# An eight-stage transformer kernel on 8 cores: rounded activations transposed in fp32, casts and a table load moved, last FFN groups cut to 448 columns

## The chip, the cores and the metric

One Trainium2 chip, all 8 cores. Every core runs the same program on its own 128 rows (four sequences of 256 rows, two cores to a sequence). The metric is the device time of the slowest core in microseconds, the median over several runs. Nothing is exchanged between the cores.

## The reference

`x` is 4 x 256 x 256, `ctx` is 4 x 256 x 64, all fp32. Eight stages follow one another, each with a residual:

```
x = x + L0_xattn(ln(x), ctx)     # one head, normalised scores, softmax
x = x + L0_ffn(ln(x))            # 16 experts of 176 (top 4) + shared expert of 704
x = x + L1_xattn(ln(x), ctx)     # 16 heads, rotary
x = x + L1_ffn(ln(x))            # quantized: gate, up 256 -> 1024, down 1024 -> 256
x = x + L2_xattn(ctx, ln(x))     # learned adjacency, top 30% of each row
x = x + L2_ffn(ln(x))            # 8 experts of 16 (top 2)
x = x + L3_xattn(ln(x), ctx)     # 16 heads, rotary
x = x + L3_ffn(ln(x))            # 16 experts of 176 (top 4) + shared expert of 704
```

The two parts whose computation the change touches:

```
def _quant_act(x):
    s = jnp.max(jnp.abs(x), axis=-1, keepdims=True) / 127.0 + EPS
    xq = jnp.clip(jnp.round(x / s), -128.0, 127.0)
...
def _qlinear(x, w):
    wq, ws = _quant_weight(w)
    xq, xs = _quant_act(x)
    y = jnp.einsum('bsi,oi->bso', xq, wq)
    return y * xs * ws
gate = jax.nn.silu(_qlinear(x, w_gate))
up = _qlinear(x, w_up)
return _qlinear(gate * up, w_down)
```

and the two big FFNs, whose hidden width is 16 x 176 + 704 = 3520.

## The kernel before

Five engines run five hand-written instruction streams that meet on semaphores; no scheduler moves anything. The order of the `wait_ge` calls and instructions in each stream is the order of the work, so a wait holds all that is behind it on its engine. X (128 x 256) stays in SBUF, and each stage begins with its normalisation: `centre` subtracts the row mean, TensorE transposes the result, ACT squares it (`squares`, L1130), and POOL raises it to the power -1/2 (`power`, L1386). GpSimd (POOL) has two jobs only: these powers, and subtractions for the big FFNs. Its stream is in order too.

**The big FFNs** (`ffn`, f = 0 and 1). The hidden width is padded to 28 x 128 = 3584 and cut into 7 groups of 512 columns (`GW`); so group 6 holds 448 real columns and 64 of zeros. Gate and up of a group are computed as a split product: `high` (L1161) on ACT casts one 128 x 1024 half of the weights to fp32r, and POOL (L1368, L1375, L1377) and DVE (L912) subtract to get the low part. Then come 12 matmuls of 512 columns (L549), SiLU on ACT, the product with the expert's score on DVE (L926), 4 transposes (L559), a copy on ACT (L1236) and 4 matmuls down (L567). Groups (0,0) and (1,2) are not split. For f = 1 the high and low parts of groups 0 and 1 are made ahead, during the attention before it: `high(1,0,0)`, `high(1,0,1)`, `high(1,1,0)` and `high(1,1,1)` (group, then 0 for gate, 1 for up), each followed on POOL by `gate_low` (two instructions of 512 columns) or `up_low` (one of 1024).

**The attentions** (`attention`, l = 0 and 1) go over 8 pairs of heads in a software pipeline. A loop index t runs to PAIRS + 5 + l, and each engine does at t what is due for pairs t-1 to t-6. For l = 1 TensorE does `scores(t-2)` (L648), `narrow(t-1)` (L636, the queries), `transposes(t-4)` (L660), `weighted(t-5)` (L670), `output(t-6)` (L678). DVE does `largest(t-2)`, which is the row maximum out of PSUM (L985) and its scaling on two numbers a row (L990), then `norm(t-3)`, a reciprocal (L997) and a 128 x 256 scaling inside SBUF (L998) for each of the two heads, then `contexts` (L1006). ACT copies the query (L1267), does two exponentials (L1280), and copies the transposed probabilities (L1288). `keep_clock` (L428) is a matmul whose result nobody reads.

**Fuses.** Products of weights alone for the second attention (`fuse`, steps 0 to 19 of l = 1) are strewn into the stages before it: TensorE computes them, ACT copies them out (L1142 to L1152). `FUSE_LAST`, the last one, is four transposes (L473) and a copy.

**The quantized FFN** (`quantized`, stage 4). DVE centres x into `qt`, finds its maximum, divides by the scale and adds `RNE` = 1.5 x 2^23, which rounds to the nearest integer (L1045). It subtracts `RNE` again and writes bf16 (`XQ`, L1048); TensorE transposes the bf16 (L733), DVE copies out of PSUM (L1054), TensorE multiplies (L741). After SiLU and the product (L1060, L1064) the same is done on 1024 hidden columns in two halves: L1071 rounds, L1074 subtracts into bf16 (`hqb`), TensorE transposes (L750), ACT copies (L1336), TensorE multiplies down (L757), DVE adds to X (L1083). The identity for the bf16 transposes, `identb`, is a load of its own in the SP queue, 15th of the program.

The loads all go through SP's one queue, in a fixed order.

## Time and profile before

| what | value |
|---|---|
| median of 3 runs | 225.49 us (225.36 to 225.50) |
| the profiled execution | 225.06 us; span of its slowest core 223.5 us |
| spans of the 8 cores | 221.7 to 223.5 us |
| TensorE busy | 196.9 us, 88% of the span |
| VectorE, ScalarE, GpSimd busy | 138.4, 116.6, 54.9 us |
| loads | 41.5 MB, 186 GB/s over the span |

A busy TensorE is not one at its peak, since matmuls overlap and their ends are modelled. The difference of 1.6 us between the execution's own time and the span lies before the first and after the last instruction. All times below, unless another core is named, are of core 0, in microseconds from the start of its span.

### The profile page before, as it was taken

The page shows a single profiled execution, that of the slowest core. Times are in us where ns is not written, and L with a number is a line of the kernel's source. Part 1 is how long each engine was busy: PE and PEld are TensorE (multiplying, and loading weights), DVE is VectorE, ACT ScalarE, POOL GpSimd, SP SyncE. Part 2 cuts the span into 40 slices and gives each one's busy share as a digit, 9 for nine tenths or more (in the row PEclk, how much of TensorE's full clock was granted, in tenths as well). Part 3 has the DMA queues.
Part 4 walks back from the last instruction along what each step waited for, and adds up shares of the span by engine and source line. Part 5 has one row for each costly group of instructions (what it writes and reads, how often), then busy time and mean ns, then how long its engine had stood idle before and what let it go on. Part 6 is the DMA issues. An engine that isn't in the chain of part 4 may idle for free.

```text
span 223.5 us, 4485 instructions; the slowest of 8 cores (221.7 to 223.5 us)
## 1 busy us (share of the span) xinstructions
PE 196.9 (88%) x1291; PEld 141.7 (63%) x1291; DVE 138.4 (62%) x387; ACT 116.6 (52%) x263; POOL 54.9 (25%) x42
## 2 busy tenths in 40 slices
PE   0987988999999989999899678996997889899995
PEld 0654457787888767877566455653664557488884
DVE  2350699968451548798667766337778446967720
ACT  2134559576234555775563746546765517456220
POOL 1001487777000000000001001054322002937300
PEclk9999999999999999999999999999599999999999
DMA  5999999999999999998914360000504100083200
GB/s 89 301 309 336 326 315 348 329 330 302 354 324 339 326 348 321 325 235 182 291 41 173 95 283 3 0 0 0 192 1 116 76 0 0 1 259 120 94 0 23
DMA packets 8615, 41.94 MB, mean 188 GB/s; under 512 B 1104, under 2 KB 1936, under 8 KB 6416
## 3 DMA queue, kind: packets, MB, share of 16 engines
q1 hardware_dynamic: 8592, 41.66, 58.8%
q8 instruction: 11, 0.18, 0.3%
q14 instruction: 12, 0.10, 0.1%
HBM read 41.53 MB, written 0.13 MB: 186 GB/s over the span
## 4 chain that ended last, share of the span: by engine, by line
PE 54%; DVE 14%; DMA 11%; issue 8%; ACT 6%; SPq 4%; DVEq 1%; POOL 1%; ACTq 0%; POOLq 0%
PE banks L567 11%; DMA ringGU<-in_w 11%; PE banks L549 10%; PE banks L648 4%; PE banks L605 3%; PE banks L559 3%; PE banks L670 3%; PE banks L678 3%; PE banks L660 3%; DVE WORK L985 3%; ACT WORK L1280 2%; PE banks L456 2%; DVE WORK L998 2%; PE banks L617 2%; PE banks L527 2%
## 5 line engine op out<-in xcount | busy, mean ns | idle before, releaser
L549 PE MATMUL banks<-WGr,XTr 128*128 128x512 f32 x144 | 37.8, 411 | 0.7 <-POOL WGr L1368 0.6
L1368 POOL TENSOR_TENSOR WGr<-ringGU,WGr 128x1024 fp32r<-128x1024 f32 x12 | 29.4, 2446 | 10.6 <-ACT WGr L1161 10.6
L549 PEld LDWEIGHTS banks<-WGr,XTr 128*128 128x128 f32 x144 | 26.8, 188 | 7.8 <-issue 2.0
L1161 ACT CAST WGr<-ringGU 128x1024 fp32r<-128x1024 f32 x24 | 24.6, 1045 | 10.3 <-DMA ringGU<-in_w 5.2
L567 PE MATMUL banks<-ringD,WORK 128*128 128x256 f32 x112 | 26.2, 379 | 0.0
L1386 POOL TENSOR_TENSOR rstd<-vare,minus_half 128x1 f32<-128x1 f32 x9 | 5.2, 583 | 70.4 <-ACT twork L1130 45.9
L567 PEld LDWEIGHTS banks<-ringD,WORK 128*128 128x128 f32 x112 | 20.3, 190 | 2.3
L1377 POOL TENSOR_TENSOR WGr<-ringGU,WGr 128x512 fp32r<-128x512 f32 x12 | 17.4, 1449 | 15.6 <-ACT WGr L1161 10.8
L1280 ACT ACTIVATE WORK<-banks,WORK,rstd 128x256 f32<-128x256 f32 x32 | 17.8, 560 | 5.6 <-DVE WORK L990 4.9
L998 DVE TENSOR_SCALAR WORK<-WORK 128x256 f32<-128x256 f32 x32 | 17.0, 530 | 3.8 <-DVE WORK L997 0.5
L985 DVE TENSOR_REDUCE WORK<-banks 128x2 f32<-128x512 f32 x16 | 11.0, 690 | 10.4 <-PE banks L648 9.3
L926 DVE SCALAR_TENSOR_TENSOR WORK<-banks,score,WORK 128x176 f32<-128x176 f32 (+12 forms) x46 | 14.5, 372 | 4.6 <-PE banks L549 3.0
L912 DVE TENSOR_TENSOR WGr<-ringGU,WGr 128x512 fp32r<-128x512 f32 x10 | 13.8, 1378 | 3.0 <-ACT WGr L1161 3.0
L648 PE MATMUL banks<-keys,queries 64*128 64x256 f32 x64 | 12.3, 461 | 2.7 <-ACT queries L1267 1.6
L660 PE MATMUL banks<-ident,WORK 128*128 128x128 f32 x64 | 11.0, 298 | 3.3 <-DVE WORK L998 1.8
L1386 POOL TENSOR_TENSOR small<-vare,plus_half 128x1 f32<-128x1 f32 x1 | 0.5, 548 | 52.4 <-DVE vare L802 52.4
L1236 ACT COPY WORK<-banks 128x512 f32<-128x512 f32 x14 | 8.1, 582 | 8.4 <-PE banks L559 8.3
L660 PEld LDWEIGHTS banks<-ident,WORK 128*128 128x128 f32 x64 | 7.7, 151 | 6.1 <-issue 6.0
L678 PE MATMUL banks<-PF,WORK 128*128 128x256 f32 x32 | 11.1, 429 | 0.1
L670 PE MATMUL banks<-WORK,values 128*64 128x128 f32 x128 | 11.0, 294 | 0.0
L1288 ACT COPY WORK<-banks 128x512 f32<-128x512 f32 x16 | 9.4, 585 | 2.2 <-PE banks L660 2.0
L456 PE MATMUL banks<-rawB 128*64 128x256 f32 x64 | 9.4, 418 | 1.0 <-ACT rotated L1139 1.0
(230 smaller groups left out, 353.2 us busy)
## 6 DMA issues: line engine op xcount, KB each, us to landing
ringGU<-in_w SPq DMA_DIRECT2D x14, 1024.0 KB, 8.6
ringD<-in_w SPq DMA_DIRECT2D x14, 512.0 KB, 13.0
rawB<-in_B SPq DMA_DIRECT2D x4, 960.0 KB, 24.6
rawB<-in_B SPq DMA_DIRECT2D x4, 896.0 KB, 12.2
rawA<-in_A SPq DMA_DIRECT2D x4, 896.0 KB, 13.2
ringGU<-in_w1ffn SPq DMA_DIRECT2D x3, 1024.0 KB, 17.1
rawA<-in_Wq SPq DMA_DIRECT2D x4, 512.0 KB, 12.3
rawA<-in_Kq SPq DMA_DIRECT2D x4, 384.0 KB, 14.1
```

What stands on the lines that cost most here:

```text
L549: last = mm(bank[:, :], XTr[:, x, k, :], WGr[:, m % 2, y, w, k * GW:(k + 1) * GW], start=(k == 0 and x + y == 0), stop=(k == KD - 1 and x ...
L567: last = mm(PB[6][:, 0:D], HT[:, n % 2, q * P:(q + 1) * P], ringD[:, ring_slot(f, g), q * D:(q + 1) * D], start=(g == 0 and q == 0), stop= ...
L648: last = mm(score_banks(l, t)[:, e, :], Q2[own, n % 2, :], keys[own, :], start=True, stop=True)
L660: last = tr(PB[7][:, (k * 2 + e) * P:(k * 2 + e + 1) * P], expw(l, t)[:, e, k * P:(k + 1) * P], ident[:, :])
L670: last = mm(PB[5][e * C:(e + 1) * C, 0:P], values[:, k, :], PT[:, n % 2, k, e, :], start=(k == 0), stop=(k == LT - 1))
L678: mm(PB[6][:, 0:D], CCT[:, n % 2, :], PF[:, t, :], start=(t == 0), stop=(t == PAIRS - 1)).then_inc(sem("y_done"), 1)
L985: most = v.tensor_reduce(nmx[:, n % 2, :], score_banks(l, t), AX.X, ALU.max, negate=True)
L998: last = v.tensor_scalar(expw(l, t)[:, e, :], expw(l, t)[:, e, :], einv[:, n % 2, e:e + 1], None, ALU.mult)
L1161: sc.copy(WGr[:, m % 2, 0, w, :], ringGU[:, ring_slot(f, g), w * KD * GW:(w + 1) * KD * GW]).then_inc(sem(("gate_high", "up_high")[w]), 1)
L1280: sc.activation(expw(l, t)[:, e, :], score_banks(l, t)[:, e, :], ACT.Exp, bias=nmr[:, n % 2, e:e + 1], scale=rstd[:, 0:1], accum_out=esum[ ...
L1368: g_.tensor_tensor(WGr[:, m % 2, 1, 1, :], ringGU[:, ring_slot(f, g), o:2 * o], WGr[:, m % 2, 0, 1, :].bitcast(F32), ALU.subtract)\
L1377: g_.tensor_tensor(WGr[:, m % 2, 1, 0, GW:2 * GW], ringGU[:, ring_slot(f, g), GW:2 * GW], WGr[:, m % 2, 0, 0, GW:2 * GW].bitcast(F32), ALU ...
```

## The change

1. **Rounded activations are transposed as they are.** L1048 and L1074 (subtract and cast to bf16) go. TensorE transposes the fp32 values that still have `RNE` in them, by the fp32 identity. For x the minimum with 127 and the subtraction are done on the way out of PSUM by DVE (in place of the copy L1054); for the hidden values ACT's copy subtracts `RNE`, without a minimum. `identb` and its load go.
2. **The scale of x.** The division of the maximum by 127 is merged into the next instruction. For that POOL's power now takes (variance + 1e-5) x 1e-10, from a new tiny DVE instruction ahead of `qt`, and waits for that one.
3. `gkeep` and `ghalf` (two tiny DVE instructions) are computed before the hidden values instead of behind them.
4. **The table load** for Exp (`tables_for(ACT.Exp)`) moves from behind `fuse(1, FUSE_DOWN)` to behind the second of the five copies of `FUSE_HIDDEN`.
5. **Casts in the second attention.** `high(1, 0, 1)` moves from t = 2 to ahead of the loop. `SPLIT_AT` (4, 6) becomes (6, PAIRS + 3): `high(1, 1, 0)` moves from t = 4 to t = 6, `high(1, 1, 1)` from t = 6 to t = 11.
6. **`FUSE_LAST` on TensorE** moves from ahead of the wait for the transposed X to t = 1, behind `narrow(0)`, where it takes the place of the `keep_clock` of t = 1.
7. **448 columns.** Group 6 of both big FFNs computes 448 columns instead of 512: gate, up, SiLU, product, the last transposes (64 rows out) and the last matmul down (64 rows in).

```
-SPLIT_AT = (4, 6)
+SPLIT_AT = (6, PAIRS + 3)
...
+def width(g):
+
+    return min(GW, HIDDEN - g * GW)
...
-            load(identb[:, :].bitcast(U16), "identb", "late_loaded")
...
-                                last = mm(bank[:, :], XTr[:, x, k, :], WGr[:, m % 2, y, w, k * GW:(k + 1) * GW],
+                                last = mm(bank[:, 0:width(g)], XTr[:, x, k, :], WGr[:, m % 2, y, w, k * GW:k * GW + width(g)],
...
-                        last = tr(PB[4][:, q * P:(q + 1) * P], hid[:, n % 2, q * P:(q + 1) * P], ident[:, :])
+                        rows = min(P, width(g) - q * P)
+                        last = tr(PB[4][0:rows, q * P:(q + 1) * P], hid[:, n % 2, q * P:q * P + rows], ident[:, :])
...
-                else:
-                    fuse(1, FUSE_LAST)
                 pe.wait_ge(sem("centred_copied"), CENTRED.index(stage) + 1)
...
-                    if l == 1 and t in range(1, 4):
+                    if l == 1 and t == 1:
+                        fuse(1, FUSE_LAST)
+                    if l == 1 and t in range(2, 4):
                         keep_clock(WARM_FIRST_PAIRS, PB[5])
...
-                    last = tr(xqT[:, k * P:(k + 1) * P], XQ[:, k * P:(k + 1) * P], identb[:, :])
+                    last = tr(PB[0][:, k * P:(k + 1) * P], qt[:, k * P:(k + 1) * P], ident[:, :])
...
-                        last = tr(hT[:, c * P:(c + 1) * P], hqb[:, half * 512 + c * P:half * 512 + (c + 1) * P], identb[:, :])
+                        last = tr(PB[half][:, c * P:(c + 1) * P], hq2[:, half * 512 + c * P:half * 512 + (c + 1) * P], ident[:, :])
...
+                v.tensor_scalar(var_eps2, mv[:, 1:2], 1e-5, 1e-10, ALU.add, ALU.mult).then_inc(sem("var_scaled"), 1)
...
-                link(v.tensor_scalar(amax, amax, 1.0 / 127.0, None, ALU.mult))
-
                 dve.wait_ge(sem("std_ready"), 1)
-                link(v.scalar_tensor_tensor(scaled, std, 1e-5, amax, ALU.mult, ALU.add))
+                link(v.scalar_tensor_tensor(scaled, amax, 1.0 / 127.0, std_eps, ALU.mult, ALU.add))
...
-                    v.tensor_scalar(XQ[:, k * P:(k + 1) * P], qt[:, k * P:(k + 1) * P], RNE + 127.0, RNE, ALU.min, ALU.subtract).then_inc(sem("xq_ready"), 1)
+                    v.tensor_scalar(qt[:, k * P:(k + 1) * P], qt[:, k * P:(k + 1) * P], xr, RNE, ALU.mult, ALU.add).then_inc(sem("xq_ready"), 1)
...
-                v.tensor_copy(XQT, PB[0][:, 0:P].bitcast(BF16).rearrange("p (k s) -> p k s", k=KD)).then_inc(sem("xqT_copied"), 1)
+                v.tensor_scalar(XQT, PB[0][:, 0:D].rearrange("p (k s) -> p k s", k=KD), RNE + 127.0, RNE, ALU.min, ALU.subtract).then_inc(sem("xqT_copied"), 1)
...
-                    v.tensor_scalar(hqb[:, half], hq2[:, half], RNE + 127.0, RNE, ALU.min, ALU.subtract).then_inc(sem("q_quant"), 1)
+                    v.tensor_scalar(hq2[:, half], hq[:, half], hr, RNE, ALU.mult, ALU.add).then_inc(sem("q_quant"), 1)
...
+                else:
+                    high(1, 0, 1)
...
-                    if l == 1 and t == 2:
-                        high(1, 0, 1)
...
-                fuse(1, FUSE_HIDDEN)
+                fuse(1, FUSE_HIDDEN[:2])
+                tables_for(ACT.Exp)
+                fuse(1, FUSE_HIDDEN[2:])
...
-                    sc.copy(hqT[:, half * 512:(half + 1) * 512], PB[half][:, 0:256].bitcast(BF16)).then_inc(sem("q_Tcopied"), 1)
+                    sc.activation(hqT[:, half * 512:(half + 1) * 512], PB[half][:, :], ACT.Copy, bias=-RNE).then_inc(sem("q_Tcopied"), 1)
                 fuse(1, FUSE_DOWN)
-                tables_for(ACT.Exp)
```

Where the casts stand. On ACT at the start of the second attention, before (a CAST is one `high`; L1130 is `squares`, L1267 the query's copy, L1280 an exponential, L1288 the probabilities' copy):

```order
L1130 ACTIVATE twork,vare<-XN 128x257 [waits centred]
L1267 COPY queries<-banks 128x128 [waits qc_done]
L1152 COPY MF<-banks 128x2x256 [waits fuse_done]
L1267 COPY queries<-banks 128x128 [waits qc_done]
L1280 ACTIVATE WORK<-banks,WORK,rstd 128x256 [waits max_done,rstd_ready]
L1280 ACTIVATE WORK<-banks,WORK,rstd 128x256
L1161 CAST WGr<-ringGU 128x1024 [waits gu_full0,up_done]
L1267 COPY queries<-banks 128x128 [waits qc_done,score_done]
```

The same place with the change (L1125, L1264, L1277 and L1156 are the lines of the same four):

```order
L1125 ACTIVATE twork,vare<-XN 128x257 [waits centred]
L1156 CAST WGr<-ringGU 128x1024 [waits gu_full0,up_done]
L1264 COPY queries<-banks 128x128 [waits qc_done]
L1147 COPY MF<-banks 128x2x256 [waits fuse_done]
L1264 COPY queries<-banks 128x128 [waits qc_done]
L1277 ACTIVATE WORK<-banks,WORK,rstd 128x256 [waits max_done,rstd_ready]
L1277 ACTIVATE WORK<-banks,WORK,rstd 128x256
```

The cast of the up half of group 0 went from behind the first pair of exponentials to ahead of the first query's copy; the two casts of group 1 went from t = 4 and 6 to t = 6 and 11.

On DVE in the quantized stage, from the maximum of x to the copy out of PSUM, before:

```order
L1037 TENSOR_REDUCE small<-WORK 128x1 [waits q_centred]
L1038 TENSOR_SCALAR small<-small 128x1 [waits dve_chain]
L1041 SCALAR_TENSOR_TENSOR small<-small 128x1 [waits dve_chain,std_ready]
L1042 RECIPROCAL small<-small 128x1 [waits dve_chain]
L1045 TENSOR_SCALAR WORK<-WORK,small 128x128 [waits dve_chain]
L1045 TENSOR_SCALAR WORK<-WORK,small 128x128 [waits picked]
L1048 TENSOR_SCALAR WORK<-WORK 128x128 [waits picked] x2
L1050 TENSOR_SCALAR small<-small,rstd 128x1 [waits rstd_ready]
L1051 TENSOR_SCALAR small<-small,wstat 128x1 [waits dve_chain]
L1052 TENSOR_SCALAR small<-small,wstat 128x1
L1054 COPY WORK<-banks 128x256 [waits dve_chain,xqT_done]
```

and with the change:

```order
L1041 TENSOR_REDUCE small<-WORK 128x1 [waits q_centred]
L1043 SCALAR_TENSOR_TENSOR small<-small 128x1 [waits dve_chain,std_ready]
L1044 RECIPROCAL small<-small 128x1 [waits dve_chain]
L1046 TENSOR_SCALAR WORK<-WORK,small 128x128 [waits dve_chain]
L1046 TENSOR_SCALAR WORK<-WORK,small 128x128
L1048 TENSOR_SCALAR small<-small,rstd 128x1 [waits rstd_ready]
L1049 TENSOR_SCALAR small<-small,wstat 128x1 [waits dve_chain]
L1050 TENSOR_SCALAR small<-small,wstat 128x1
L1052 TENSOR_SCALAR WORK<-banks 128x256 [waits dve_chain,xqT_done]
```

One tiny and two 128-column instructions are gone from between the maximum and the copy, and the copy reads fp32 where it read bf16.

## Rows read from the trace of the kernel before

**Rows 1.** The cores: span, mean granted clock of TensorE.

```profile
core 0: 223.5 us, clock 0.985
core 1: 223.0 us, clock 1.000
```

**Rows 2.** The chain that ended last, in order: start, length, what.

```profile
9.94 23.95 DMA ringGU<-in_w
...
212.02 2.79 PE banks L549 x12
```

**Rows 3.** Windows: stretch, length, busy (instructions) by engine, clock, DMA share, GB/s.

```profile
30.00:34.00 4.00, 2.84 (x14) 1.77 (x13) 4.00 (x8) 0.78 (x2) 3.56 (x2) 1.00 1.02 308
```

**Rows 4.** Timeline: start, length, instruction, [idle before, releaser]. x into bf16.

```profile
121.66 0.15 DVE L1038 TENSOR_SCALAR small<-small 128x1 f32<-128x1 f32 x1
122.98 0.36 DVE L1048 TENSOR_SCALAR WORK<-WORK 128x128 bf16<-128x128 f32 x2
124.08 0.29 DVE L1054 COPY WORK<-banks 128x256 bf16<-128x256 bf16 x1 [0.17 <-DVE small L1052]
```

**Rows 5.** Timeline: an fp32 copy of DVE out of PSUM, 128 x 256.

```profile
139.06 0.42 DVE L817 COPY XT<-banks 128x256 f32<-128x256 f32 x1 [0.64 <-PE banks L421]
```

**Rows 6.** Timeline: the hidden values; four fp32 transposes elsewhere.

```profile
130.58 0.88 DVE L1071 TENSOR_SCALAR WORK<-WORK,small 128x512 f32<-128x512 f32 x2
131.94 0.72 PE L750 MATMUL banks<-identb,WORK 128*128 128x128 bf16 x8 [1.04 <-DVE WORK L1074]
132.42 1.07 ACT L1336 COPY WORK<-banks 128x512 bf16<-128x512 bf16 x2 [0.83 <-PE banks L750]
134.08 0.60 PE L473 MATMUL banks<-ident,MFT 128*128 128x128 f32 x4
```

**Rows 7.** Timeline: ACT's third copy of FUSE_HIDDEN; the table load; TensorE's extra matmuls.

```profile
129.27 0.37 ACT L1142 COPY rotated<-banks 128x256 f32<-128x256 f32 x1 [1.09 <-PE banks L452]
137.86 1.28 ACT L1169 ACT_TABLE_LOAD   x1
142.99 1.13 PE L428 MATMUL banks<-keys 128*128 128x256 f32 x4
```

**Rows 8.** L998 over the whole span (min/median/max ns); second attention, first pairs.

```profile
L998 DVE TENSOR_SCALAR WORK<-WORK x32: 352/353/2333, 80.2 to 175.7; 128x256 f32<-128x256 f32 x32
...
149.50 1.26 POOL L1377 TENSOR_TENSOR WGr<-ringGU,WGr 128x512 fp32r<-128x512 f32 x1
150.89 0.23 DVE L990 TENSOR_SCALAR WORK<-WORK,rstd 128x2 f32<-128x2 f32 x1 [0.18 <-DVE WORK L985]
153.71 2.33 DVE L998 TENSOR_SCALAR WORK<-WORK 128x256 f32<-128x256 f32 x1
153.55 2.35 POOL L1368 TENSOR_TENSOR WGr<-ringGU,WGr 128x1024 fp32r<-128x1024 f32 x1 [2.78 <-ACT WGr L1161]
```

**Rows 9.** Core 1, timeline: the two-number scaling while POOL subtracts.

```profile
162.11 1.26 POOL L1377 TENSOR_TENSOR WGr<-ringGU,WGr 128x512 fp32r<-128x512 f32 x1
162.78 0.62 DVE L990 TENSOR_SCALAR WORK<-WORK,rstd 128x2 f32<-128x2 f32 x1
```

**Rows 10.** Timeline: end of the second attention.

```profile
178.15 0.58 ACT L1288 COPY WORK<-banks 128x512 f32<-128x512 f32 x1 [1.07 <-PE banks L660]
181.91 0.48 DVE L814 TENSOR_SCALAR XN<-X,small 128x128 f32<-128x128 f32 x2
183.14 0.55 POOL L1386 TENSOR_TENSOR rstd<-vare,minus_half 128x1 f32<-128x1 f32 x1 [14.02 <-ACT twork L1130]
```

**Rows 11.** Timeline: the power that opens this attention on core 0, and both on core 1.

```profile
147.77 0.55 POOL L1386 TENSOR_TENSOR rstd<-vare,minus_half 128x1 f32<-128x1 f32 x1 [7.32 <-ACT twork L1130]
...
148.76 0.55 POOL L1386 TENSOR_TENSOR rstd<-vare,minus_half 128x1 f32<-128x1 f32 x1 [7.31 <-ACT twork L1130]
...
182.68 0.55 POOL L1386 TENSOR_TENSOR rstd<-vare,minus_half 128x1 f32<-128x1 f32 x1 [14.02 <-ACT twork L1130]
```

**Rows 12.** Windows, core 0: the columns are those of rows 3.

```profile
155.00:160.00 5.00, 3.98 (x17) 2.86 (x16) 3.88 (x11) 3.15 (x9) 1.06 (x2) 0.60 0.61 200
```

More of the change, by code:

```diff
@@ L78, in __call__ @@
         self.eng.wait_ge(self.sem, self.at)
+def width(g):
+    return min(GW, HIDDEN - g * GW)
 def expert_pieces(g):
-    edges = [e * FE for e in range(E + 1)] + [FT * P]
+    edges = [e * FE for e in range(E + 1)] + [HIDDEN]
     pieces = []
@@ L113, in build @@
         ident = sb("ident", [P, P])
-        identb = sb("identb", [P, P], BF16)
         ones = sb("ones", [P, P])
@@ L144, in build @@
         plus_half = sb("plus_half", [P, 1])
-        small = sb("small", [P, 24])
-        gsig, ghalf, gkeep, unused = (small[:, n:n + 1] for n in range(4))
+        small = sb("small", [P, 26])
+        gsig, ghalf, gkeep = (small[:, n:n + 1] for n in range(3))
+        unused = {ACT.Exp: small[:, 3:4], ACT.Silu: small[:, 25:26]}
         nmax, rsum, rinv, gexp = (small[:, n:n + 1] for n in range(4, 8))
         amax, xs, xr, sg, su, hmax, hs, hr, ys = (small[:, n:n + 1] for n in range(8, 17))
-        minus_rstd, half_rstd, rstd2, scaled, std, xsum, kept = (small[:, n:n + 1] for n in range(17, 24))
+        minus_rstd, half_rstd, rstd2, scaled, std_eps, xsum, kept, var_eps2 = (small[:, n:n + 1] for n in range(17, 25))
         pr = sb("pr", [P, EX])
@@ L526, in gate_up_whole @@
                         for k in range(KD):
-                            last = mm(bank[:, :], XT[:, k, :], ringGU[:, ring_slot(f, g), (w * KD + k) * GW:(w * KD + k + 1) * GW],
+                            own = (w * KD + k) * GW
+                            last = mm(bank[:, 0:width(g)], XT[:, k, :], ringGU[:, ring_slot(f, g), own:own + width(g)],
                                       start=(k == 0), stop=(k == KD - 1))
@@ L566, in down @@
                     for q in range(GT):
-                        last = mm(PB[6][:, 0:D], HT[:, n % 2, q * P:(q + 1) * P], ringD[:, ring_slot(f, g), q * D:(q + 1) * D],
+                        rows = min(P, width(g) - q * P)
+                        last = mm(PB[6][:, 0:D], HT[0:rows, n % 2, q * P:(q + 1) * P], ringD[0:rows, ring_slot(f, g), q * D:(q + 1) * D],
                                   start=(g == 0 and q == 0), stop=(g == NG - 1 and q == GT - 1))
@@ L1068, in quantized @@
                 halves = [slice(c * 512, (c + 1) * 512) for c in range(2)]
-                taken = picks[0] + 1
                 for half in halves:
-                    picked(v.tensor_scalar(hq2[:, half], hq[:, half], hr, RNE, ALU.mult, ALU.add))
-                for c, half in enumerate(halves):
-                    dve.wait_ge(sem("picked"), taken + c)
-                    v.tensor_scalar(hqb[:, half], hq2[:, half], RNE + 127.0, RNE, ALU.min, ALU.subtract).then_inc(sem("q_quant"), 1)
-                dve.wait_ge(sem("g_ready"), 1)
-                v.tensor_scalar(gkeep, gsig, -0.5, 0.5, ALU.mult, ALU.add)
-                link(v.tensor_scalar(ghalf, gsig, 0.125, 0.125, ALU.mult, ALU.add))
+                    v.tensor_scalar(hq2[:, half], hq[:, half], hr, RNE, ALU.mult, ALU.add).then_inc(sem("q_quant"), 1)
+                dve.wait_ge(sem("g_halved"), 1)
                 dve.wait_ge(sem("aT_done"), 1)
@@ L1400, in _ @@
             norm("squared", 2)
-            pool.wait_ge(sem("var_ready"), 3)
-            power(std, plus_half, "std_ready")
+            pool.wait_ge(sem("var_scaled"), 1)
+            g_.tensor_tensor(std_eps, var_eps2, plus_half[:, :], ALU.pow).then_inc(sem("std_ready"), 1)
             norm("var_ready", 3)
@@ L1432, in shared_layouts @@
     a["ident"] = np.eye(P, dtype=np.float32)
-    a["identb"] = bf16_of_01(np.eye(P))
     def groups(gate, up, down):
```

21 lines of the change are left out of this document (8 added, 13 removed).

## Prediction

> **What bounds the kernel now.** I read the cores first: eight cores with hardly different spans, core 0 last at 223.5, core 1 at 223.0, and only core 0 of the two with a mean clock below 1 [rows 1]. Then the chain that ended last. Up to 33.9 it is a load: ACT's cast of the fourth weight group waits for it [rows 2]. From there it is TensorE nearly all the way, and in both big FFNs every group repeats one pattern, of which the 12 matmuls of 512 columns take 2.79 [rows 2]. Three places are different, and there the timeline is the view to read. (a) In the quantized stage TensorE waits for a string of DVE instructions on x [rows 4] and again on the hidden values [rows 6]. (b) In the second attention DVE's scaling of the probabilities, 0.353 in the median, takes 2.33 at 153.71; POOL's subtraction runs from 153.55 to 155.90, and DVE ends at 156.04 [rows 8]. The same stands at a second L998 some 13 us later under the other 1024-column subtraction. So a DVE instruction inside SBUF is held until POOL's is over. TensorE, which wants the scaled probabilities, runs out of work each time. (c) Behind the first of these, core 0's TensorE is granted 0.60 of full speed on average between 155 and 160, which is time at the 1.2 GHz level [rows 12]; before it TensorE had idled, as (b) says. From power to power this attention takes 183.14 - 147.77 = 35.37 on core 0 and 182.68 - 148.76 = 33.92 on core 1, whose clock stayed at 2.4 GHz [rows 10, 11]. The lower clock cost core 0 about 1.45.
>
> **448 columns.** 12 matmuls of group 6 lose 64 of 512 columns: 2.79 x 64 / 512 = 0.35 per FFN, twice, 0.70 [rows 2]. TensorE goes from one group to the next without idle there. The four transposes and four matmuls down stay four instructions of the same moving length; I take nothing for them, nor for ACT and DVE, which have TensorE's previous matmuls down as cover (should that cover be short, they are shorter too). Bounds: 0 (if a start-up cost sets the pace of a matmul) and 0.70.
>
> **`identb`.** 32 KB fewer ahead of the load that bounds the head. At 308 GB/s [rows 3] that is 0.1; many small rows may cost more. SP's issue itself is ahead of the data and costs nothing. I take 0.15, bounds 0 and 0.4.
>
> **x into bf16.** L1038 goes, 0.15 and what the next one waits behind it for its result [rows 4]: about 0.2. The new power input is one tiny instruction later on DVE; POOL's result still comes before that. L1048 goes: DVE's next instruction started 0.28 after L1048 did, and takes its place. Two fp32 transposes are longer than two in bf16, by roughly 0.1 to 0.2, but DVE's three tiny scalings run meanwhile and end last, as now (L1054 is released by L1052 [rows 4]). The copy itself now reads fp32: 0.42 for 0.29 [rows 4, 5], 0.13 worse. Together 0.2 + 0.28 - 0.13 = 0.35 gained. The Silu table load ahead of ACT's next step stays covered.
>
> **Hidden values.** Count from the start of L1071, 130.58 [rows 6]. Before, TensorE began to transpose at +1.36 and ACT's two copies ended at 133.49, +2.91. After, the first half is rounded at +0.44, TensorE starts at about +0.6. Four fp32 transposes take 0.60 where four in bf16 took half of 0.72; the halves follow one another to +1.8, and ACT's second copy, 0.58 in fp32 [rows 10], ends at +2.45 to 2.5. Behind it only four of the eight matmuls down are left. The X of this stage comes 0.55 earlier. A copy with a constant may be 0.05 slower than one without. With x's share: **0.90**, bounds 0.5 and 1.1.
>
> **`gkeep`, `ghalf`** run in DVE's wait for TensorE's products: nothing.
>
> **The table load.** 1.28 [rows 7], put ahead of the copy L1142, before which ACT idled 1.09 [rows 7]. That copy comes 0.3 late; the two behind it wait for TensorE as well, and the copies of the hidden values start on time. Where the load came from, it held `squares` and so rstd, to 139.1 by its row. But DVE's result that hangs on it meets TensorE only at 144.0, when the extra matmuls [rows 7] end, which TensorE reaches by its own work: I take 0 gained, bounds -0.35 and 0.1. The Trainium skill (ScalarE: Activation LUTs, What ACT_TABLE_LOAD costs) says that a switch costs a drain beside the load, about 2.66 us together. By that L1142 and all behind it would be 1.4 later, the copies of the hidden values 0.35 late, and the time 223.45. The trace speaks against it: behind the load [rows 7] ACT's next instruction starts at once.
>
> **`FUSE_LAST`** takes the place of an idle wait before and of a `keep_clock` of the same length now; the first scores come 0.0 to 0.1 earlier.
>
> **The casts.** `high(1,0,1)` now runs at 147.5 to 148.5, in ACT's wait for the first query, so it costs ACT nothing, and ACT loses no time at t = 2 and t = 4. On POOL, `up_low(0)` follows L1377 without a pause: 150.72 to 153.1. The 2.33 [rows 8] is then gone, as POOL is finished. But in its place stands L990 of pair 0, at 150.89 or up to 0.1 earlier. This scaling of two numbers is held too: on core 1 one takes 0.62 instead of 0.23, to POOL's end [rows 9]. So the first row maxima are ready at 153.1 and not 151.1, the first exponentials 2.0 later. DVE then has the first probabilities scaled at about 155.2 instead of 156.0. Scores of pair 2 come 1.0 later, but the cast at t = 4 no longer stands ahead of the exponentials of pair 3 (1.0 back). Following both engines to the transposes of pair 2, I get 0.6 gained; from there TensorE sets the pace. At t = 6 the two short subtractions of group 1 take the place of the long one: DVE is held twice for up to 1.2 and may slip in between, 0.3 better. At t = 11 `up_low(1)` starts when the last copy of probabilities and the cast are done: 178.7 + 1.0 + 0.1 + 2.35 is about 182.2. X's centring at 181.91 is inside SBUF and is held until then, 0.3 lost; the power at 183.14 is not reached [rows 10]. Sum for the attention: 0.6 + 0.3 - 0.3 = **0.6**.
>
> **The sum.** 0.70 + 0.15 + 0.90 + 0 + 0.6 = 2.35. The profiled execution took 225.06 with its span of 223.5; if core 0 keeps its spell at 1.2 GHz, its span is 221.15. The median was 225.49, 0.43 above the profiled one; taken from the median: **223.1**.
>
> **Rivals.**
> - *L990 slips through* (0.20). POOL's next instruction starts at 150.72 and L990 may come at 150.79, so 0.1 decides. If it gets in, the exponentials start on time, the hold falls on L990 of pair 1, where ACT has slack since its cast is gone, and the attention gains 2.0 instead of 0.6: 221.7. The Trainium skill (SBUF — State Buffer, Who interferes with whom) says that whichever is issued first has the shared ports for the whole instruction: by that both courses are possible and the order of issue decides.
> - *The clock falls on the core that sets the end* (0.12). While L990 is held TensorE idles 2.0 in one piece ahead of pair 2's scores. If core 1 loses its clock there for as long as core 0 did, it ends at 223.0 + 1.45 - 2.35 = 222.1, the kernel at 224.05.
> - *Slower* (0.06). The same mechanism at two places, ahead of pair 2 and at the double hold of t = 6 to 7, each for a full 1.45, with the held L990 so late that the attention gains nothing by itself: 223.0 - 1.75 + 2.9 = 224.15 of span, 226.1. It decides from two spells on the slowest core; with one it stays a gain. For it: half of the cause is there already on core 0. Against: no core of this trace pays twice.
> - *448 columns do nothing* (0.10): the part of the change that may not do what it says: 223.8.
> - *The table load has its drain* (0.04): 223.45.
>
> **Numbers.** The forecast itself has 0.48, with its bounds from 222.5 to 223.6. The range of 221.3 to 224.4 takes in the first two rivals and the small ones, and leaves out the slower case and the ends. A change below 0.2% (0.45) can't be told from none here. Faster 0.91, same 0.03, slower 0.06.
>
> **What would show it.** Group 6's 12 matmuls at about 2.44. X of the quantized stage 0.9 earlier against its start, the copy that was L1142 0.3 late and the hidden copies not. `up_low(0)` at about 3 after the power that opens the attention; L990 of pair 0 at over 2 us; no L998 above 0.4 before t = 6. If that L990 is at 0.23, the first rival holds. Power to power at 33.0 to 33.4 on a core that keeps 2.4 GHz. A window of half clock ahead of pair 3 on most cores, or a hidden-values part that is no shorter, would make the prediction wrong.

## The result

The changed kernel takes 223.11 us in the median of 4 runs, against 225.50 of the kernel before on the same chip (4 runs); the ratio to it is 0.9883, 95% interval 0.9857 to 0.9910. One of the four executions (227.24), in which two cores of one die had a lower clock and took 4 us longer, is left out of that ratio, as such executions are of all ratios below. The profiled execution took 223.08, its slowest core, now core 1, 221.5. Forecast were 223.1 and a range of 221.3 to 224.4.

Line numbers move by a few: L949, L1032 and L1078 are the residuals that were L946, L1029 and L1083, L1382 is the power, L1364 and L1371/L1373 are POOL's subtractions, L993 and L1001 the two scalings (L990, L998), L988 the maximum, L553, L564 and L573 the FFN's matmuls, transposes and matmuls down, L817 and L820 DVE's centring and its copy out of PSUM.

The cores after, span and mean granted clock (answers to [rows 1]; two cores of eight left out that read like the others):

```profile
core 0: 221.2 us, clock 0.985
core 1: 221.5 us, clock 0.983
core 2: 219.8 us, clock 1.000
core 3: 220.8 us, clock 0.990
...
core 6: 221.0 us, clock 0.992
core 7: 219.8 us, clock 1.000
```

Cores 2 and 7, which never leave 2.4 GHz, are 1.7 ahead of core 1. Core 1's windows (columns as in [rows 3]) show where it does:

```profile
151.00:155.00 4.00, 2.03 (x13) 1.28 (x12) 3.16 (x7) 2.44 (x9) 1.38 (x1) 1.00 0.28 86
155.00:160.00 5.00, 4.82 (x30) 3.46 (x31) 3.53 (x12) 3.27 (x13) 0.00 (x0) 0.66 0.43 141
182.00:186.00 4.00, 4.00 (x12) 3.19 (x13) 2.38 (x17) 2.24 (x5) 0.00 (x0) 0.64 0.64 213
```

TensorE is busy 2.03 of 4.00 while L993 is held and behind it, then works at a mean of 0.66 of full speed, which is mostly the 1.2 GHz level; and it falls a second time, at the start of the last FFN.

So the stages are compared core by core. Each column is a difference of two rows of the same core; "quantized to opening" goes from the residual of the first attention to the power that opens the second, "attention" from that power to the closing one, "FFN 1" from there to the end of the span. A spell is a stretch in which a core is granted the 1.2 GHz level.

| kernel, core | quantized to opening | attention | FFN 1 | span |
|---|---|---|---|---|
| before, core 2 (2.4 GHz throughout) | 28.52 | 33.91 | 40.30 | 222.3 |
| after, core 2 (2.4 GHz throughout) | 27.27 | 32.98 | 40.15 | 219.8 |
| before, core 0 (one spell) | 28.51 | 35.37 | 40.36 | 223.5 |
| before, core 1 (2.4 GHz throughout) | 28.50 | 33.92 | 40.32 | 223.0 |
| after, core 1 (two spells) | 27.41 | 33.72 | 40.72 | 221.5 |

Core 2 gained 1.25, 0.93, 0.15, and 0.17 ahead of the quantized stage: 2.5 in all. That is nearly the forecast's 2.35, but with other terms. Core 1 gained only 1.5, since it now pays twice for the lower clock. The start of the cores is spread by about a microsecond (the residual of FFN 0 stands between 65.81 and 67.20 before, 65.70 and 66.61 after), so nothing below a few tenths can be read from the first 66 us.

**The quantized stage**, core 1 after (answers to [rows 4 to 7]):

```profile
123.92 0.42 DVE L1052 TENSOR_SCALAR WORK<-banks 128x256 bf16<-128x256 f32 x1 [0.17 <-DVE small L1050]
...
127.72 0.43 ACT L1142 COPY GF<-banks 128x128 f32<-128x128 f32 x2
128.17 1.28 ACT L1164 ACT_TABLE_LOAD   x1
...
129.47 0.20 ACT L1164 ACTIVATE small<-minus_half 128x1 f32<-128x1 f32 x1
129.57 0.35 ACT L1137 COPY rotated<-banks 128x256 f32<-128x256 f32 x1
...
130.71 0.88 DVE L1071 TENSOR_SCALAR WORK<-WORK,small 128x512 f32<-128x512 f32 x2 [0.46 <-DVE small L1068]
...
131.34 1.07 PE L753 MATMUL banks<-ident,WORK 128*128 128x128 f32 x8 [0.46 <-DVE WORK L1071]
...
132.07 1.09 ACT L1333 ACTIVATE WORK<-banks 128x512 bf16<-128x512 f32 x2 [0.51 <-PE banks L753]
...
134.00 0.48 DVE L1078 SCALAR_TENSOR_TENSOR X<-banks,small,X 128x256 f32<-128x256 f32 x1 [1.62 <-PE banks L760]
```

This core's L1032 stands at 119.65. X comes 14.35 behind it, where it came 15.09: 0.74 earlier. The hidden copies end at 133.16, 2.45 behind the start of L1071, as worked out. The copy L1137, at 9.92 behind the residual, is 0.09 earlier than before and not 0.3 late: its matmuls come 0.41 earlier, and the table load, for which it waits, takes 0.32 of that back.

One pause of DVE moved. Before, core 0, it stood ahead of the second tiny instruction behind the maximum; after, it is the 0.46 ahead of L1071 above:

```profile
130.19 0.21 DVE L1066 TENSOR_SCALAR small<-small,wstat 128x1 f32<-128x1 f32 x1 [0.30 <-DVE small L1065]
```

**The second attention**, core 1 after (answers to [rows 8, 10, 11]):

```profile
147.06 0.55 POOL L1382 TENSOR_TENSOR rstd<-vare,minus_half 128x1 f32<-128x1 f32 x1 [8.01 <-ACT twork L1125]
...
150.04 2.34 POOL L1364 TENSOR_TENSOR WGr<-ringGU,WGr 128x1024 fp32r<-128x1024 f32 x1
150.15 2.26 DVE L993 TENSOR_SCALAR WORK<-WORK,rstd 128x2 f32<-128x2 f32 x1 [0.18 <-DVE WORK L988]
...
154.17 0.70 PE L652 MATMUL banks<-keys,queries 64*128 64x256 f32 x4 [1.97 <-ACT queries L1264]
...
164.89 1.23 DVE L1001 TENSOR_SCALAR WORK<-WORK 128x256 f32<-128x256 f32 x1
165.93 1.31 POOL L1373 TENSOR_TENSOR WGr<-ringGU,WGr 128x512 fp32r<-128x512 f32 x1
166.30 1.10 DVE L1001 TENSOR_SCALAR WORK<-WORK 128x256 f32<-128x256 f32 x1
...
177.41 2.34 POOL L1364 TENSOR_TENSOR WGr<-ringGU,WGr 128x1024 fp32r<-128x1024 f32 x1 [10.16 <-ACT WGr L1156]
...
179.50 0.53 DVE L817 TENSOR_SCALAR XN<-X,small 128x128 f32<-128x128 f32 x2
...
180.78 0.55 POOL L1382 TENSOR_TENSOR rstd<-vare,minus_half 128x1 f32<-128x1 f32 x1 [1.02 <-ACT twork L1125]
```

A scaling of two numbers a row takes 2.26, to 0.03 behind the end of POOL's subtraction, on all eight cores (2.25 or 2.26). ACT's exponentials and the query's copy behind them wait for it, and TensorE idles 1.97 ahead of pair 2's scores. At t = 6 the two short subtractions hold DVE twice. The centring of X, 0.53 for 0.48, is hardly held.

**Group 6 of the last FFN**, core 1 after (answers to [rows 2]): first the timeline, then the chain, then all matmuls down in a window at its end (duration in ns, min/median/max), and last the 16 matmuls down of the kernel before on core 0:

```profile
209.82 2.79 PE L553 MATMUL banks<-WGr,XTr 128*128 128x448 f32 x12
...
215.05 3.81 PE L573 MATMUL banks<-ringD,WORK 128*128 128x256 f32 x16
```

```profile
210.17 2.44 PE banks L553 x12
```

```profile
L573 PE MATMUL banks<-ringD,WORK x20: 376/379/480, 213.8 to 218.5; 128*128 128x256 f32 x18, 64*128 64x256 f32 x2
L573 PEld LDWEIGHTS banks<-ringD,WORK x18: 183/190/192, 214.0 to 218.3; 128*128 128x128 f32 x16, 64*128 64x128 f32 x2
```

```profile
217.25 3.62 PE L567 MATMUL banks<-ringD,WORK 128*128 128x256 f32 x16
```

In the chain the 12 matmuls of 448 columns have 2.44 (2.79 of the timeline counts their ends; its number for 512 columns is 3.15). But the last 16 matmuls down take 3.81, where they took 3.62: the first of the two records on 64 rows lasts 0.480 where the median of all is 0.379.

### The profile page after: what moved, and what is told of

It reads as the page before. It is cut to its first block, busy times and chain, and to the rows that moved or that the text cites. A ratio compares the mean times of both kernels' runs of the same rounds, so it can differ in the third digit from the quotient of the medians.

```text
span 221.5 us, 4466 instructions; the slowest of 8 cores (219.8 to 221.5 us)
## 1 busy us (share of the span) xinstructions
PE 196.2 (89%) x1289; PEld 141.5 (64%) x1289; DVE 139.1 (63%) x383; ACT 117.0 (53%) x263; POOL 53.7 (24%) x42
## 4 chain that ended last, share of the span: by engine, by line
PE 64%; DVE 16%; issue 10%; ACT 7%; DMA 1%; POOL 1%; DVEq 1%; ACTq 0%; POOLq 0%
PE banks L553 13%; PE banks L573 10%; PE banks L652 4%; PE banks L609 3%; PE banks L459 3%; PE banks L682 3%; PE banks L674 3%; PE banks L564 3%; PE banks L664 3%; PE banks L621 2%; DVE WORK L988 2%; ACT WORK L1277 2%; PE banks L635 2%; DVE WGr L915 2%; PE banks L531 2%
## 5 line engine op out<-in xcount | busy, mean ns | idle before, releaser
L553 PE MATMUL banks<-WGr,XTr 128*128 128x512 f32 (+1 forms) x144 | 38.6, 417 | 1.2 <-POOL WGr L1364 0.6
L553 PEld LDWEIGHTS banks<-WGr,XTr 128*128 128x128 f32 x144 | 27.8, 196 | 8.5 <-issue 2.9
L1364 POOL TENSOR_TENSOR WGr<-ringGU,WGr 128x1024 fp32r<-128x1024 f32 x12 | 29.0, 2416 | 13.8 <-ACT WGr L1156 13.8
L1156 ACT CAST WGr<-ringGU 128x1024 fp32r<-128x1024 f32 x24 | 24.6, 1046 | 9.3 <-PE banks L553 6.4
L573 PE MATMUL banks<-ringD,WORK 128*128 128x256 f32 (+1 forms) x112 | 26.6, 381 | 0.0
L573 PEld LDWEIGHTS banks<-ringD,WORK 128*128 128x128 f32 (+1 forms) x112 | 20.2, 190 | 2.8 <-issue 0.7
L1277 ACT ACTIVATE WORK<-banks,WORK,rstd 128x256 f32<-128x256 f32 x32 | 17.8, 561 | 6.1 <-DVE WORK L993 5.3
L1373 POOL TENSOR_TENSOR WGr<-ringGU,WGr 128x512 fp32r<-128x512 f32 x12 | 16.9, 1404 | 16.6 <-ACT WGr L1156 11.8
L1382 POOL TENSOR_TENSOR rstd<-vare,minus_half 128x1 f32<-128x1 f32 x9 | 4.9, 548 | 57.2 <-ACT twork L1125 33.6
L915 DVE TENSOR_TENSOR WGr<-ringGU,WGr 128x512 fp32r<-128x512 f32 x10 | 17.8, 1781 | 0.2 <-ACT WGr L1156 0.2
L988 DVE TENSOR_REDUCE WORK<-banks 128x2 f32<-128x512 f32 x16 | 11.0, 690 | 10.5 <-PE banks L652 9.0
L652 PE MATMUL banks<-keys,queries 64*128 64x256 f32 x64 | 11.8, 443 | 3.9 <-ACT queries L1264 2.7
L1001 DVE TENSOR_SCALAR WORK<-WORK 128x256 f32<-128x256 f32 x32 | 12.9, 404 | 3.4
L1398 POOL TENSOR_TENSOR small<-small,plus_half 128x1 f32<-128x1 f32 x1 | 0.5, 548 | 52.4 <-DVE small L1038 52.4
L664 PE MATMUL banks<-ident,WORK 128*128 128x128 f32 x64 | 10.5, 289 | 2.0 <-ACT WORK L1285 1.3
```

The source lines that it names most:

```text
L553: last = mm(bank[:, 0:width(g)], XTr[:, x, k, :], WGr[:, m % 2, y, w, k * GW:k * GW + width(g)], start=(k == 0 and x + y == 0), stop=(k == ...
L573: last = mm(PB[6][:, 0:D], HT[0:rows, n % 2, q * P:(q + 1) * P], ringD[0:rows, ring_slot(f, g), q * D:(q + 1) * D], start=(g == 0 and q == ...
L652: last = mm(score_banks(l, t)[:, e, :], Q2[own, n % 2, :], keys[own, :], start=True, stop=True)
L664: last = tr(PB[7][:, (k * 2 + e) * P:(k * 2 + e + 1) * P], expw(l, t)[:, e, k * P:(k + 1) * P], ident[:, :])
L915: v.tensor_tensor(WGr[:, m % 2, 1, 0, 0:GW], ringGU[:, ring_slot(f, g), 0:GW], WGr[:, m % 2, 0, 0, 0:GW].bitcast(F32), ALU.subtract)\
L1156: sc.copy(WGr[:, m % 2, 0, w, :], ringGU[:, ring_slot(f, g), w * KD * GW:(w + 1) * KD * GW]).then_inc(sem(("gate_high", "up_high")[w]), 1)
```

## Experiments

Twelve kernels, in groups that share one chip and the runs of the kernel before. Ratios are to the kernel before on the same chip.

**The last matmul down on 128 rows.** The rows added are those of zero weights.

```
-    rows = min(P, width(g) - q * P)
-    last = mm(PB[6][:, 0:D], HT[0:rows, n % 2, q * P:(q + 1) * P], ringD[0:rows, ...],
+    last = mm(PB[6][:, 0:D], HT[:, n % 2, q * P:(q + 1) * P], ringD[:, ...],
```

> The changed kernel, but the last matmul down of group 6 works on all 128 rows again in both big FFNs; the 448 columns and the 64-row transpose stay. Theory: the 64-row matmul does not overlap with the one before it as a full one does (one took 0.480 us instead of 0.379, and it starts late), which costs 0.2 in each FFN; then the last 16 matmuls down take 3.62 as before the change instead of 3.81, group 6's products to X take 0.2 less in both FFNs, and the kernel is 0.4 faster than the changed one (ratio to the kernel before 0.9865 where the changed one has 0.9883). Rival: the 0.2 comes from the 64-row transpose or from the 64 stale rows, and nothing changes.

On core 5, which keeps 2.4 GHz:

```profile
212.99 3.62 PE L572 MATMUL banks<-ringD,WORK 128*128 128x256 f32 x16
```

3.62 again, and FFN 1 takes 39.95 to 40.04 on the four cores without a spell there, where it took 40.15 to 40.24. The 64-row transpose and the 448 columns stayed, so the 0.2 is the 64-row matmul's. The kernel's time, 223.17 (ratio 0.9886, 0.9855 to 0.9918), does not show it: this time the other four cores had a spell at the start of FFN 1, and six one in the attention.

**448 columns alone**, on the kernel before (item 7 of the change).

> The kernel before with the 448 columns alone. As predicted: 0.70 faster (ratio 0.9969). Theory after the trace: 0.37 less for 12 matmuls and 0.2 more for the last down group, 0.17 to 0.18 net in each FFN, 0.35 in all (ratio 0.9984); core 0's group 6 to X of FFN 1 at 9.15 against 9.32. Rival: no effect of columns at all, ratio 1.000.

225.20, ratio 0.9986 (0.9964 to 1.0008), which is not told apart from no change; the stage shows it. FFN 1 takes 40.17 to 40.29 on the eight cores, against 40.30 to 40.43 on the seven of before without a spell there. The means differ by 0.11, those of the changed kernel by 0.16, so two such stages give 0.2 to 0.3. The columns do what they should (0.35 a stage in the chain); over half of it is given back by the rows.

**The quantized stage alone**, on the kernel before (items 1 to 3).

> The kernel before with the quantized stage of the change (rounded activations transposed in fp32, merged scale, gkeep and ghalf earlier) and without identb; 512 columns, casts and table load as before. Theory: X of this stage 0.74 to 0.9 earlier against its start, the opening power of the second attention 0.9 to 1.1 earlier, and the kernel 0.9 to 1.1 faster plus 0.1 for identb (ratio 0.9951 to 0.9956). Rival: the gain is eaten by the extra matmuls that TensorE has to run anyway before the second attention, then the power comes less than 0.4 earlier and the ratio is above 0.998.

224.92, ratio 0.9967 (0.9946 to 0.9988). X 14.38 behind the residual, the opening power at 27.80, on all eight cores. So the stage gives 0.71 and not the 0.9 to 1.1 expected, and 0.4 to 0.5 of what the changed kernel gains there is something else. What one sees on core 0 is:

```profile
137.35 1.28 ACT L1164 ACT_TABLE_LOAD   x1
...
139.38 0.55 POOL L1381 TENSOR_TENSOR rstd<-vare,minus_half 128x1 f32<-128x1 f32 x1 [3.30 <-ACT twork L1125]
...
143.52 0.30 PE L779 MATMUL banks<-ident,a 128*128 128x128 f32 x1 [0.24 <-DVE a L1102]
```

TensorE waits 0.24 for the result that hangs on the table load.

**The table load put back**, in the changed kernel.

```
-                fuse(1, FUSE_HIDDEN[:2])
-                tables_for(ACT.Exp)
-                fuse(1, FUSE_HIDDEN[2:])
+                fuse(1, FUSE_HIDDEN)
...
                 fuse(1, FUSE_DOWN)
+                tables_for(ACT.Exp)
```

> The changed kernel with the table load for Exp back behind FUSE_DOWN. As predicted: no effect, the power that opens the second attention stays at 27.27 to 27.42 after the residual of the first attention. Theory after the kernel with the quantized stage alone (27.80 there): the load costs 0.4 to 0.5 where it stood, because squares and with it rstd and TensorE's next matmuls come later; then the power is at 27.75 to 27.85 here and the ratio 0.990 to 0.991. Rival: the 0.4 to 0.5 came from another phase of the clock or from the shape of this stage with the casts moved, and it is 27.3 to 27.4.

224.16, ratio 0.9942 (0.9919 to 0.9965). The opening power stands at 27.77 to 27.79 on all cores, and TensorE waits again, on core 1 for 0.32:

```profile
143.41 0.30 PE L779 MATMUL banks<-ident,a 128*128 128x128 f32 x1 [0.32 <-DVE a L1102]
```

Against the changed kernel (27.27 to 27.43) the table load's place is worth 0.4 to 0.5. But this hangs on a second wait. POOL's power ahead of this stage took 0.86 on some cores and 0.55 on others, and where it took 0.86, TensorE is late by that too. On the kernel before, core 0 first, then core 2:

```profile
136.05 0.86 POOL L1386 TENSOR_TENSOR rstd<-vare,minus_half 128x1 f32<-128x1 f32 x1 [14.09 <-DVE vare L802]
...
136.37 0.55 POOL L1386 TENSOR_TENSOR rstd<-vare,minus_half 128x1 f32<-128x1 f32 x1 [14.09 <-DVE vare L802]
...
144.36 0.30 PE L776 MATMUL banks<-ident,a 128*128 128x128 f32 x1 [0.24 <-DVE a L1107]
```

With the load put back, the two cores whose power took 0.86 show no such wait of TensorE, and the other six do (0.16 to 0.32). With the load moved, twelve cores of the kernels below and of full_rows have the 0.86. On eleven of them the opening power stands at 27.58 to 27.75 (the twelfth had half clock in this stage): there the move is worth 0.2 at most. The changed kernel had 0.55 on all eight cores of its profile. On every core a DVE instruction with both inputs in SBUF (`AXsum`, 0.42 to 0.43) starts 0.03 to 0.04 behind that power, whether it takes 0.86 or 0.55; that the two get into each other's way is likely, but was not tried.

**The casts alone**, on the kernel before (items 5 and 6).

> The kernel before with the casts of the second attention and FUSE_LAST at their new places, nothing else. Theory: L990 of pair 0 is held for over 2 us in place of L998, power to power is 33.0 on a core that keeps 2.4 GHz (33.9 before) and 33.6 to 34.1 on one that does not; the slowest core, which had 35.37 in the profile before, gains 0.6 to 1.4 (ratio 0.994 to 0.997). Rival: the gain of the changed kernel in this stage comes from the 448 columns or from the stage ahead of it (other phase of the clock), and power to power stays at 33.9 or more on cores that keep 2.4 GHz.

225.12, ratio 0.9979 (0.9960 to 0.9997). L990 of pair 0 takes 2.20 to 2.25, and power to power is 32.96 to 33.01 on the four cores without a spell, 34.08 to 34.14 on three and 33.72 on one. So the 0.93 comes with items 5 and 6 together; three cores of eight lose it again to the clock and one most of it. `FUSE_LAST` was not moved by itself, but the first scores start 1.44 behind the power before (core 0) and 1.41 behind it after (core 1), so up to there it gives 0.03.

**The first cast back at t = 2**, in the changed kernel.

```
-                else:
-                    high(1, 0, 1)
                 base = l * PAIRS
...
                         exps(t - 2)
+                    if l == 1 and t == 2:
+                        high(1, 0, 1)
```

> The changed kernel with the up cast of group 0 back at t = 2; the two casts of group 1 stay late. Theory: L993 of pair 0 is 0.23 again and the 2.33 is back on L1001 of pair 0; power to power is 33.3 to 33.6 at 2.4 GHz, so that of the 0.93 that the casts gained (33.91 to 32.98) 0.3 to 0.6 came from this cast and the rest from the later ones at t = 6 and 11. Rival: all of the gain is the first cast's (33.9 here), or none of it is (33.0 here).

223.40, ratio 0.9906 (0.9872 to 0.9940). L1001 of pair 0 takes 2.33 again. Power to power is 33.15 to 33.20 without a spell: of the 0.93 the first cast's new place gave 0.19, less than the 0.3 to 0.6 expected; the other 0.74 is that of the two later casts, with `FUSE_LAST`. One core had half clock in the stage ahead too, with the opening power at 29.33.

**ACT scales the maxima of pair 0**, in the changed kernel; DVE then has nothing inside SBUF to do there.

```
-                    if l == 1:
+                    if l == 1 and t:
                         link(most)
-                        if t == 0:
+                        if t == 1:
                             dve.wait_ge(sem("rstd_ready"), norms[0])
...
-                    if l == 0:
+                    if l == 0 or t == 0:
                         sc.activation(nmr[:, n % 2, :], nmx[:, n % 2, :], ACT.Copy, scale=rstd[:, 0:1])
```

> The changed kernel, but for pair 0 of the second attention ACT does the two-number scaling (as the first attention does for every pair), so DVE has nothing inside SBUF to do when up_low(0) starts. Theory: the hold of 2.26 on L993 of pair 0 is what delays the first exponentials and makes TensorE idle; without it the first exponentials start at about 4.1 after the opening power and not 5.6, the reciprocal of pair 0 is held at most 0.9, power to power falls from 32.98 to 31.8 to 32.3 on a core that keeps 2.4 GHz, the half-clock windows between 153 and 159 are gone on most cores, and the kernel is 1.0 to 2.0 faster than the changed one (ratio 0.980 to 0.984). Rival: the hold only moves, to the reciprocal and L1001 of pair 0 in the same 2.3 us, and TensorE waits as long as now: power to power stays at 32.8 to 33.1.

220.97, ratio 0.9799 (0.9771 to 0.9828). Power to power is 31.30 or 31.31 on all eight cores, and none has a half-clock spell in the attention. Core 1:

```profile
150.79 2.35 POOL L1364 TENSOR_TENSOR WGr<-ringGU,WGr 128x1024 fp32r<-128x1024 f32 x1
150.89 0.29 ACT L1274 ACTIVATE WORK<-WORK,rstd 128x2 f32<-128x2 f32 x1
151.28 0.56 ACT L1277 ACTIVATE WORK<-banks,WORK,rstd 128x256 f32<-128x256 f32 x1
```

POOL's subtraction is where it was, and ACT runs beside it at once. The hold cost 1.67 (32.98 - 31.31), more than I allowed, and the clock behind it 0.6 to 1.15 more on the cores that lost it.

**Short pieces on POOL**, in the changed kernel: `up_low` of groups 0 and 1 as four subtractions of 256 columns.

```
+                    if f == 1 and g < 2:
+                        for own in range(4):
+                            own = slice(own * P * 2, (own + 1) * P * 2)
+                            last = g_.tensor_tensor(WGr[:, m % 2, 1, 1, own], ...
+                        last.then_inc(sem("up_low"), 1)
+                        return
```

> The changed kernel, but up_low of groups 0 and 1 in the second attention is four subtractions of 256 columns instead of one of 1024. Theory: a held DVE instruction gets its turn between two POOL instructions, so L993 of pair 0 is held for at most 0.7 instead of 2.26; power to power falls by 0.9 to 1.6 against 32.98 on a core at 2.4 GHz, ratio 0.981 to 0.985. Rival: POOL's next piece wins the port again each time, so that L993 still takes 2 us or more, and four start-ups on POOL make it 0.2 to 0.6 longer; then power to power is 33.0 to 33.6.

222.46, ratio 0.9867 (0.9839 to 0.9895), power to power 32.14 to 32.17 on all eight cores. Core 0:

```profile
150.00 2.78 POOL L1367 TENSOR_TENSOR WGr<-ringGU,WGr 128x256 fp32r<-128x256 f32 x4
150.12 0.63 DVE L993 TENSOR_SCALAR WORK<-WORK,rstd 128x2 f32<-128x2 f32 x1 [0.18 <-DVE WORK L988]
```

DVE gets its turn behind the first piece. This saves 0.82 of the 1.67, just short of the 0.9 expected; a later L993 is held 0.80, and POOL needs 0.43 more in all. Taking the instruction off DVE is the better cure.

**Both repairs**, and then **group 1's gate cast at t = 9** (`SPLIT_AT = (9, PAIRS + 3)`), where DVE has no probabilities left to scale.

> The changed kernel with two edits: ACT scales the maxima of pair 0 in the second attention, and the last matmul down of group 6 works on 128 rows. Theory: the two add up, since they lie in different stages: power to power 31.3, from the closing power to the end 39.95 on a core without half clock there (40.17 with 64 rows), 0.4 faster than with the first edit alone, ratio 0.978. Rival: the earlier end of the attention brings FFN 1 to wait for its weights, so the end stays at 40.2 after the power.

220.86, ratio 0.9776 (0.9739 to 0.9814): power to power 31.29 to 31.33, FFN 1 at 39.98 on three cores, but with a spell (40.50 to 40.71) on five. The weights are not late.

> As both_fixes, and the cast of group 1's gate half goes from t = 6 to t = 9, where DVE has scaled its last probabilities. Theory: the two holds of L1001 (1.23 and 0.73) are what makes TensorE idle 0.57 ahead of the transposes of that pair; without them power to power is 30.7 to 30.9 on a core at 2.4 GHz, ratio 0.975 to 0.976. Rival: ACT's cast of 1.05 at t = 9 and the subtractions on POOL reach the closing part of the attention (POOL ends with up_low later than DVE's centring of X), and power to power is 31.3 to 31.8.

220.13, ratio 0.9729 (0.9691 to 0.9767): power to power 30.53 to 30.59. That is 0.76 more. On both_fixes TensorE still waits for a held scaling at t = 6, here on core 1; that wait is gone:

```profile
164.78 0.63 PE L663 MATMUL banks<-ident,WORK 128*128 128x128 f32 x4 [0.58 <-DVE WORK L1000]
```

ACT's cast left t = 6 with it, and what each of the two gave is not told apart.

**Two matmuls nobody reads ahead of FFN 1**, added to late_casts and to both_fixes.

```
                     keep_clock(WARM_FFN_NORM)
                 centred_transposes(stage)
+                if f:
+                    keep_clock(2, PB[5])
```

> As late_casts, with two matmuls more that nobody reads, put behind the transposes of X ahead of FFN 1, where TensorE waits 0.68 for DVE's copy. Theory: the half clock at the start of FFN 1 (0.5 to 0.6 on two or three cores of eight in most profiles) follows on TensorE's pauses there, and with them filled the time from the closing power to the end is 39.95 to 40.1 on all eight cores. Rival: it comes from something else and two or three cores still show 40.5; or the two matmuls end behind DVE's copy and all cores show 0.1 more.

> As both_fixes, with the two matmuls that nobody reads behind the transposes of X ahead of FFN 1. In the profile of both_fixes five of eight cores took 40.50 to 40.71 from the closing power to the end, the other three 39.98. Theory: TensorE's pauses there are what the lower clock follows on; with them filled all eight cores take 39.95 to 40.1, and the kernel is 0.2 to 0.6 faster than both_fixes (whose ratio was 0.9776). Rival: the eight clean cores of late_casts_warm were chance, or due to the later casts; then two or more cores show 40.5 here too.

219.91 (ratio 0.9734, 0.9694 to 0.9774) and 220.22 (0.9751, 0.9727 to 0.9774). FFN 1 takes 39.95 to 40.11 on fifteen of the sixteen cores and 40.22 on the other. Without these matmuls 2 and 5 of eight cores took 40.47 or more, and 3 of eight in the changed kernel. It is no full cure: in one further execution of late_casts_warm (221.39) two cores took 219.8 and 219.6 at a mean clock of 0.991, the other six 217.2 to 218.0; where they lost it no trace shows. The first 24 matmuls of FFN 1 on core 5, both_fixes first, then with the two matmuls:

```profile
179.24 0.59 PE L517 MATMUL banks<-mixing,XT 128*128 128x17 f32 x4 [0.68 <-DVE XT L819]
179.94 7.36 PE L553 MATMUL banks<-WGr,XTr 128*128 128x512 f32 x24
```

```profile
177.41 0.60 PE L431 MATMUL banks<-keys 128*128 128x256 f32 x2
178.25 0.59 PE L519 MATMUL banks<-mixing,XT 128*128 128x17 f32 x4 [0.24 <-DVE XT L821]
178.95 5.83 PE L555 MATMUL banks<-WGr,XTr 128*128 128x512 f32 x24
```

5.83 instead of 7.36, with a pause of 0.24 instead of 0.68 ahead. On both_fixes the median is 0.6 lower, though on another chip and with intervals that overlap; on late_casts nothing is shown (ratios 0.9734 with, 0.9729 without). late_casts and late_casts_warm are both 2.7% below the kernel before, where the changed kernel is 1.2% below it.

## Why the prediction was right, and where it was not

The time, the sign and the range held. That the time came out to 0.01 is luck, and not the sum's merit: the casts' term too low and the table load put at nothing stood against two terms too high and a clock that fell on the core that sets the end. Core 0 too, which was to end at 221.15 with one spell, ended at 221.2 with two.

- **448 columns**: 0.70 forecast. The 12 matmuls gave their 0.35 a stage, but "I take nothing" for the matmuls down was wrong: fewer rows are not free. The 64-row matmuls cost 0.2 a stage, and 0.2 to 0.3 was gained in all. The Trainium skill (TensorE: Matmul & The Clock Gate, LDWEIGHTS) says that the time of a weight load goes by its columns and not by its rows. The trace agrees on the load itself, 0.183 to 0.186 for 64 rows and 0.190 for 128; the loss shows in the matmul behind the full ones (0.480), and full_rows takes it away; what in the engine makes it was not found.
- **`identb`**: 0.15, not separated: it would have to be read from the first 66 us, whose spread between cores is about 1. Left open.
- **x and hidden values**: 0.90 forecast, 0.71 to 0.74 measured. The copy of x started 0.55 earlier and took 0.13 longer, so that TensorE's products came 0.42 earlier (forecast 0.35). The hidden values gave 0.48 (forecast 0.55). Between them lies what I did not have. DVE had a pause of 0.30 ahead of the second tiny instruction behind the maximum; that one is gone, and in its place stands one of 0.46 ahead of L1071, on every core, which takes 0.16 back. What moves it was not found.
- **The table load**: 0 forecast, 0.4 to 0.5 measured on cores whose power took 0.55: the step that failed most. It said that TensorE reaches the extra matmuls by its own work and that they end with DVE's result, which was true on core 0, to 0.1. But there POOL's power L1386 took 0.86 and held TensorE up. On four of the eight cores it took 0.55, and on core 2, one of these, TensorE came 0.3 earlier and waited 0.24 for DVE's result. I had read the one core. In the changed kernel that power takes 0.55 on all eight, and there the load, where it delays `squares`, would set the time. Where it takes 0.86 with the load moved, 0.2 at most is gained, so for a core like core 0 the forecast was nearly right. The drain was not there: the load starts at 128.17, right behind copies that end at 128.15, and ACT's ACTIVATE at 129.47, right behind the load's 128.17 + 1.28. The Trainium skill (ScalarE: Activation LUTs, What ACT_TABLE_LOAD costs) has 1.38 for it; the measurement decides, and that rival fell.
- **The casts**: 0.6 forecast, 0.93 measured at 2.4 GHz. The hold of L993 is as forecast, on all cores, so the rival that it slips through fell. The terms were mis-sized. The first cast's new place gave 0.19. The two later casts gave 0.74 with `FUSE_LAST` and with the loss at the end already off; the forecast had, for these, what the cast gone from t = 4 gives (inside its 0.6), 0.3 at t = 6 and 0.3 lost at the end. That loss was 0.05: I had counted the whole overlap, although POOL ends 0.25 behind the centring's start (177.41 + 2.34 against 179.50) and the centring's first instruction takes 0.28 by itself. Which part of the 0.6 was too low no run takes apart.
- **The clock**: I assumed that core 0 keeps one spell. In place of it core 1, without one before, has two, which cost 33.72 - 32.98 = 0.74 and 40.72 - 40.15 = 0.57. That is the rival in which the clock falls on the core that sets the end, and the slower rival's two spells, at another second place (the start of FFN 1) and for less than 1.45 each. They cost 1.31 where core 0 paid 1.45, and so hardly changed the sum. The prediction had named half clock ahead of pair 3 on most cores as a sign of being wrong. It came: six of eight cores had a spell at about that place, which cost them 0.6 to 1.15 (power to power 33.59 to 34.14 against 32.98). The time held all the same, since each spell was cheaper than 1.45 and other terms gave more than forecast. That TensorE's pauses bring the spells is what the runs that took pauses away speak for: no spell in the attention on any core without the hold or with one of 0.63, and none at the start of FFN 1 on sixteen cores with the pause filled. Which core gets one, in a given run, stays open.

## What to carry to other kernels

A subtraction on POOL costs what it holds up on DVE: place it where DVE reads PSUM or idles, and if that can't be, give the one held instruction to another engine, which here took the ratio from 0.9883 to 0.9799, over two thirds of what the whole change had given. When a wait is priced at nothing because another ends at the same time, look at the other cores: one where the cover is shorter shows what the next one is. Cutting the streamed columns of a matmul saves their share, while cutting rows may cost more than it saves.
